# Two heads' attention scores at a time on the two halves of TensorE's rows, in both layers of a two-layer tower

### What is the reference?

```python
# layer 0: 16 query heads of 64, 4 key heads, window of 128, a slope per head
q = rmsnorm(x @ wq.T, q_norm_w).reshape(b, s, 16, 64).transpose(0, 2, 1, 3)
k = rmsnorm(x @ wk.T, k_norm_w).reshape(b, s, 4, 64).transpose(0, 2, 1, 3)
k = jnp.repeat(k, 4, axis=1)
scores = jnp.einsum('bhqd,bhkd->bhqk', q, k) * scale + bias[None]   # bias: slope * distance, -inf outside
probs = softmax(scores)
# layer 1: 16 heads of 16, full attention
q, k = apply_rope(layer_norm(q), layer_norm(k))
attn = softmax(jnp.einsum('bqhd,bkhd->bhqk', q * 16 ** -0.5, k))
```

### What does the change do?

The scores of heads 2j and 2j+1 are computed together. The even head's matmuls contract over rows 0 to 63 and write bank 0, the odd head's over rows 64 to 127 and write bank 1; they are issued alternately. The shift's one-hot matmul is split in the same way, with a copy of the shift in rows 64 to 79 and a selector `identh` that has the unit in both halves. Layer 0's keys are kept once, in 12 slots in place of 16. In layer 1 the columns of q and k are permuted so that the two heads of a pair have their 16 rows in different halves; one masked key tile, by `pairmask`, serves both heads. The pair's first matmul waits until both banks have been read, and in layer 1 one exponential reads both banks. The stretches stay as many as before and the order strings are the same.

```diff
-        qk = sb("qk", [P, 16, TP])
+        qk = sb("qk", [P, 12, TP])
...
-                        m = mm(PS[0:tn, 5 + h % 3, kc:kc + kn], qkb[:, j, t0:t0 + tn],
-                               qkb[:, 8 + 4 * (h % 2) + g, k0:k0 + kn])
+                        m = mm(PS[0:tn, 5 + h % 3, kc:kc + kn], qkb[rows, j, t0:t0 + tn],
+                               qkb[rows, 8 + g, k0:k0 + kn])
...
             def att0(i):
-                def score(h):
-                    j, g = h // 2, h // 4
-                    if h >= 2:
-                        pe.wait_ge(biased0.sem, biased0.at(i, h - 1))
-                    for t in range(3):
+                halves = (slice(0, 64), slice(64, P))
+
+                def scores(j, tiles):
+                    if j and 0 in tiles:
+                        pe.wait_ge(biased0.sem, biased0.at(i, 2 * j))
+                    for t in tiles:
                         (q0, qn), c0 = QR0[t], QC0[t]
-                        o = PS[0:TT, h % 2, c0:c0 + qn]
-                        mm(o, qk[:, 8 + 4 * (h % 2) + g, t * TT:(t + 1) * TT], qk[:, j, q0:q0 + qn], True, False)
-                        m = mm(o, identb[:, h:h + 1].broadcast_to([P, TT]), shift0[:, q0:q0 + qn], False, True)
-                    m.then_inc(scores0.sem, 1)
+                        for s, rows in enumerate(halves):
+                            mm(PS[0:TT, s, c0:c0 + qn], qk[rows, 8 + j // 2, t * TT:(t + 1) * TT],
+                               qk[rows, j, q0:q0 + qn], True, False)
+                        for s, rows in enumerate(halves):
+                            h = 2 * j + s
+                            m = mm(PS[0:TT, s, c0:c0 + qn], identh[rows, h:h + 1].broadcast_to([64, TT]),
+                                   shift0[rows, q0:q0 + qn], False, True)
+                    if 2 in tiles:
+                        m.then_inc(scores0.sem, 1)
...
                     if j < 7:
-                        score(2 * j + 2)
+                        scores(j + 1, (0,))
                     yield
                     if j < 7:
-                        score(2 * j + 3)
+                        scores(j + 1, (1, 2))
                     yield
...
-                for h in range(H):
-                    c = h // 8
-                    if h >= 2:
-                        pe.wait_ge(probs1.sem, probs1.at(i, h - 1))
-                    pe.wait_ge(km_ready.sem, km_ready.at(i, h + 1))
-                    for t in range(2):
-                        o = PS[:, h % 2, 256 * t:256 * t + 256]
-                        mm(o, km[:, h % 4, t * P:(t + 1) * P], qr[:, c, 0:256], True, False)
-                        m = mm(o, identb[:, h:h + 1].broadcast_to([P, P]), shift1[:, 0:256], False, True)
-                    m.then_inc(scores1.sem, 1)
-                    yield
-                    if h % 4 == 1 and h > 4:
-                        context(h // 4 - 1)
+                def scores(n, t):
+                    if t == 0:
+                        if n:
+                            pe.wait_ge(probs1.sem, probs1.at(i, n))
+                        pe.wait_ge(km_ready.sem, km_ready.at(i, n + 1))
+                    for s, rows in enumerate(halves):
+                        mm(PS[:, s, 256 * t:256 * t + 256], km[rows, n % 4, t * P:(t + 1) * P],
+                           qr[rows, n // 4, 0:256], True, False)
+                    for s, rows in enumerate(halves):
+                        h = 2 * n + s
+                        m = mm(PS[:, s, 256 * t:256 * t + 256], identh[rows, h:h + 1].broadcast_to([64, P]),
+                               shift1[rows, 0:256], False, True)
+                    if t == 1:
+                        m.then_inc(scores1.sem, 1)
+
+                for n in range(8):
+                    scores(n, 0)
+                    yield
+                    scores(n, 1)
+                    yield
+                    if n % 2 == 0 and n:
+                        context(n // 2 - 1)
+                    yield
                     yield
...
-                for r0, n in ((0, 8), (64, 12)):
-                    A(qkb[r0:r0 + 64, n:n + 4, :], qk[r0:r0 + 64, n:n + 4, 0:T], ACT.Copy).then_inc(qk0_bf16.sem, 1)
+                A(qkb[:, 8:12, :], qk[:, 8:12, 0:T], ACT.Copy).then_inc(qk0_bf16.sem, 1)
...
-                for h in range(H):
-                    if h % 4 == 2 and h > 4:
-                        keep(h // 4 - 1)
+                for n in range(8):
+                    if n % 2 and n > 1:
+                        keep(n // 2 - 1)
                     yield
-                    act.wait_ge(scores1.sem, scores1.at(i, h + 1))
-                    if h >= 8:
-                        act.wait_ge(pv1.sem, pv1.at(i, h // 4 - 1))
-                    A(pr1[:, h % 8, :, :], PS[:, h % 2, :].rearrange("p (t n) -> p t n", t=2), ACT.Exp)\
-                        .then_inc(probs1.sem, 1)
+                    act.wait_ge(scores1.sem, scores1.at(i, n + 1))
+                    if n >= 4:
+                        act.wait_ge(pv1.sem, pv1.at(i, n // 2 - 1))
+                    A(pr1[:, 2 * n % 8:2 * n % 8 + 2, :, :], PS[:, 0:2, :].rearrange("p b (t n) -> p b t n", t=2),
+                      ACT.Exp).then_inc(probs1.sem, 1)
...
-                    for r, m in ((slice(0, P), n),) if n < 8 else ((slice(0, 64), n), (slice(64, P), n + 4)):
-                        V.scalar_tensor_tensor(qk[r, m, 0:T], qk[r, m, 0:T], qkw0[r, n:n + 1],
-                                               PS[r, 4 + n // 8, 0:T], ALU.mult, ALU.mult)\
-                            .then_inc(qk0_ready.sem, 1)
+                    V.scalar_tensor_tensor(qk[:, n, 0:T], qk[:, n, 0:T], qkw0[:, n:n + 1],
+                                           PS[:, 4 + n // 8, 0:T], ALU.mult, ALU.mult).then_inc(qk0_ready.sem, 1)
...
-                    dve.wait_ge(scores0.sem, scores0.at(i, h + 1))
+                    dve.wait_ge(scores0.sem, scores0.at(i, h // 2 + 1))
...
-                    V.tensor_scalar(km[:, h % 4, :], qr[:, 2 + c, 0:256], headmask[:, c, h:h + 1], None,
+                    V.tensor_scalar(km[:, n % 4, :], qr[:, 2 + n // 4, 0:256], pairmask[:, n % 4:n % 4 + 1], None,
                                     ALU.mult).then_inc(km_ready.sem, 1)
```

More of the change, by code:

```diff
@@ L218, in build_tower @@
         headmask = table("headmask", [P, C, H])
+        pairmask = table("pairmask", [P, 4])
         collect = table("collect", [P, 4, H])
@@ L238, in build_tower @@
         identb = sb("identb", [P, H], BF16)
+        identh = sb("identh", [P, H], BF16)
         w8b = sb("w8b", [P, C, 256], BF16)
@@ L275, in build_tower @@
         qks = sb("qks", [TT, 4, 6])
-        qkb = sb("qkb", [P, 16, T], BF16)
+        qkb = sb("qkb", [P, 12, T], BF16)
         vx = sb("vx", [TT, 3, KV, 64])
@@ L348, in build_tower @@
         qk0_wide = signal("qk0_wide", 1)
-        qk0_ready = signal("qk0_ready", 16)
-        qk0_bf16 = signal("qk0_bf16", 4)
+        qk0_ready = signal("qk0_ready", 12)
+        qk0_bf16 = signal("qk0_bf16", 3)
         rough0 = signal("rough0", H)
@@ L353, in build_tower @@
         max0_turned = signal("max0_turned", 1)
-        shift0_ready = signal("shift0_ready", 1)
-        scores0 = signal("scores0", H)
+        shift0_ready = signal("shift0_ready", 2)
+        scores0 = signal("scores0", 8)
         biased0 = signal("biased0", H)
@@ L383, in build_tower @@
         q1b_ready = signal("q1b_ready", 1)
-        kmb_ready = signal("kmb_ready", H)
-        km_ready = signal("km_ready", H)
+        kmb_ready = signal("kmb_ready", 8)
+        km_ready = signal("km_ready", 8)
         rough_last = signal("rough_last", 2)
@@ L391, in build_tower @@
         max1_turned = signal("max1_turned", 1)
-        shift1_ready = signal("shift1_ready", 2)
+        shift1_ready = signal("shift1_ready", 3)
         slast_ready = signal("slast_ready", 1)
@@ L395, in build_tower @@
         last_probs = signal("last_probs", 2)
-        scores1 = signal("scores1", H)
-        probs1 = signal("probs1", H)
+        scores1 = signal("scores1", 8)
+        probs1 = signal("probs1", 8)
         pv1 = signal("pv1", 4)
@@ L484, in build_tower @@
         tail_chain = sem("tail_chain")
-        SETUP_DVE = 48
+        SETUP_DVE = 47
         SETUP_ACT = 4
@@ L767, in first @@
                     if h % 8 == 0:
-                        pe.wait_ge(qk0_bf16.sem, qk0_bf16.at(i, 3 + h // 8))
+                        pe.wait_ge(qk0_bf16.sem, qk0_bf16.at(i, 2 + h // 8))
                     j, g = h // 2, h // 4
+                    rows = slice(64 * (h % 2), 64 * (h % 2) + 64)
                     if h >= 3:
@@ L782, in first @@
                 yield
-                pe.wait_ge(shift0_ready.sem, shift0_ready.at(i, 1))
+                pe.wait_ge(shift0_ready.sem, shift0_ready.at(i, 2))
                 yield
             def att0(i):
-                def score(h):
-                    j, g = h // 2, h // 4
-                    if h >= 2:
-                        pe.wait_ge(biased0.sem, biased0.at(i, h - 1))
```

(77 more changed lines are left out.)

### What did one profiled run look like?

How to read it: one execution, slowest core, us unless ns; L and a number is a source line. 1 busy time by engine, 2 the same in 40 slices (tenths; PEclk the granted TensorE clock), 3 DMA queues, 4 the chain that set the end, 5 groups by cost and what they waited for, 6 DMA issues and landing times.

```text
span 5518.9 us, 100998 instructions
## 1 busy us (share of the span) xinstructions
PE 4778.2 (87%) x35013; PEld 3527.6 (64%) x35013; DVE 3228.7 (59%) x11088; ACT 1640.3 (30%) x3617; POOL 754.0 (14%) x1764
## 2 busy tenths in 40 slices
PE   3788898898889889888898998899899888989847
PEld 2666666666666666666666666666666666666525
DVE  4465656656565665566566556565665656565442
ACT  1233332332333223333322333332233333323111
POOL 2111111101111110111111111111110111100000
PEclk8899999999999999999999999999999999999766
DMA  1000000000000000000000000000000000000000
GB/s 58 3 3 5 5 5 5 5 3 4 4 5 5 5 5 3 5 3 5 5 5 5 3 5 3 5 5 5 5 5 3 3 5 5 3 3 3 3 27 1
DMA packets 19062, 33.95 MB, mean 6 GB/s; under 512 B 3118, under 2 KB 12640, under 8 KB 17936
## 3 DMA queue, kind: packets, MB, share of 16 engines
q1 hardware_dynamic: 10128, 18.92, 1.0%
q10 hardware_dynamic: 8448, 8.42, 0.6%
HBM read 18.84 MB, written 8.50 MB: 5 GB/s over the span
## 4 chain that ended last, share of the span: by engine, by line
PE 69%; DVE 18%; issue 7%; ACT 4%; DMA 0%; SPq 0%; DVEq 0%; POOL 0%; ACTq 0%; POOLq 0%
PE PS L678 68%; DVE t_qk L1479 2%; DVE t_mtok L1609 2%; DVE t_qkb L1594 2%; DVE PS L1488 1%; ACT t_h L1166 1%; DVE t_sq L1540 1%; ACT t_qkb L1189 1%; DVE t_qr L1582 1%; PE PS L725 1%; ACT t_qkb L1193 1%; DVE t_mtok L1488 1%; ACT t_qk L1178 0%; DVE t_qkb L1550 0%; DVE t_sq L1549 0%
## 5 line engine op out<-in xcount | busy, mean ns | idle before, releaser
L678 PE MATMUL PS<-t_shift,t_identb 128*128 128x256 bf16 (+4 forms) x2592 | 656.8, 256 | 0.0
L678 PE MATMUL PS<-t_qr,t_km 128*128 128x256 f32 x2048 | 630.6, 408 | 1.1 <-issue 0.6
L678 PE MATMUL PS<-t_qkb 128*128 128x256 bf16 (+3 forms) x2560 | 403.6, 287 | 235.4 <-ACT t_qkb L1193 119.5
L678 PE MATMUL PS<-t_qk 128*86 128x214 f32 (+2 forms) x3072 | 606.3, 312 | 0.5 <-ACT t_shift L1197 0.5
L678 PEld LDWEIGHTS PS<-t_qkb 128*86 128x86 bf16 (+2 forms) x2560 | 222.1, 129 | 447.9 <-ACT t_qkb L1193 132.1
L1488 DVE CUSTOM_DVE_ANT_0 PS<-PS,t_biasq 86x86 f32<-86x86 f32 (+2 forms) x1536 | 436.6, 350 | 115.3 <-PE PS L678 115.1
L1502 DVE SCALAR_TENSOR_TENSOR t_att<-t_relm,PS 86x470 f32<-86x470 f32 x512 | 323.6, 637 | 236.3 <-PE PS L678 222.7
L1206 ACT ACTIVATE t_att<-t_att 86x470 f32<-86x470 f32 x512 | 301.5, 589 | 478.2 <-DVE t_att L1502 478.2
L678 PEld LDWEIGHTS PS<-t_qk 128*86 128x86 f32 x3072 | 388.9, 161 | 81.9 <-issue 16.4
L678 PEld LDWEIGHTS PS<-t_qr,t_km 128*128 128x128 f32 x2048 | 340.9, 203 | 111.7 <-issue 29.7
L1271 ACT ACTIVATE t_att<-PS 128x512 f32<-128x512 f32 x512 | 300.9, 594 | 254.5 <-PE PS L678 252.0
(11 more groups left out here) (306 smaller groups left out, 8875.9 us busy)
## 6 DMA issues: line engine op xcount, KB each, us to landing
t_img<-in_x SPq DMA_DIRECT2D x32, 256.0 KB, 2.6
out_tokens<-t_osb ACTq DMA_DIRECT2D x32, 172.0 KB
out_tokens<-t_osb ACTq DMA_DIRECT2D x32, 85.0 KB
t_wq<-in_wq SPq DMA_DIRECT2D x1, 1024.0 KB
t_wo<-in_wo SPq DMA_DIRECT2D x1, 1024.0 KB
t_wq<-in_ew SPq DMA_DIRECT2D x1, 1024.0 KB, 6.8
t_wo<-in_ew SPq DMA_DIRECT2D x1, 1024.0 KB, 8.9
t_biasq<-in_ew SPq DMA_DIRECT2D x1, 1024.0 KB, 12.1
```

Of the source, the lines that this page charges most:

```text
L678: return pe.matmul(o, l, r, start=start, stop=stop, skip_group_check=loose)
```

### What were the times without the change?

| what | value |
| --- | --- |
| time, median of 3 runs (lowest to highest) | 5521.37 us (5514.07 to 5523.19) |
| profiled execution: its time, its span | 5520.75 us, 5518.9 us |
| TensorE matmul busy | 4778.2 us (87%) |
| TensorE weight load busy | 3527.6 us (64%) |
| VectorE busy | 3228.7 us (59%) |
| ScalarE busy | 1640.3 us (30%) |
| GpSimd busy | 754.0 us (14%) |
| chain that ended last | TensorE 69%, VectorE 18%, issue 7%, ScalarE 4% |

### What was expected?

The prediction took TensorE's own order of work to set the time at both score stages. It summed 5521 - 407 - 60 + 96 to about 5155 us, between 4990 and 5400, with faster at 0.88.

### Faster or slower?

The edit cost 0.92% of the run time.

The changed kernel takes 5571.1 us (median of 4 runs, 5562.47 to 5577.84), the kernel before 5520.62 us (4 runs): the ratio is 1.0092, with a 95% interval from 1.0075 to 1.011. It is slower by 0.9%.

The account below looks back on a forecast made before the run.

Parts of the forecast that it names:

- If the two row halves run side by side, a pair costs what a head cost: Score matmuls of both layers on TensorE: overlapping halves would take away half of 1070 us.
- the rival of no overlap: Score matmuls: row halves do not overlap, leaving only added drain waits and the 60 us; about 5560 us, slower given 0.09.
- A pair at 0.62 of two heads, a gain of 407 us: Scores of both layers on TensorE: a pair estimated at 0.62 of two heads' time, minus 407 us.
- its own price of 0.13 us a weight load: Layer 1 scores: 0.13 us per weight load, so a pair's 12 loads per two key tiles nearly fill the halved time.
- 60 us from fewer normalisations and copies before the rough scores: Before layer 0's rough scores: half of TensorE's 119.5 us wait for ScalarE's bf16 copies goes, minus 60 us.
- 3 us an image for draining both banks, 96 us: Between pairs in both layers: both banks must drain before the next pair; 3 us an image, plus 96 us.

### Why was the prediction wrong?

**The main cause.** The change does what it was thought to do to TensorE's work, and TensorE's clock takes the gain back. The clock has two levels, 1.2 and 2.4 GHz, and the profile gives its mean as a share of the higher: 0.917 before, 0.830 after. Counted as if all at full clock, the work fell by 498 us; the time at half clock rose from 916 to 1891 us, which costs 487 us; idle time rose by 52 us. That leaves the 0.9% by which the kernel became slower.

That the rows at work bear on the clock was shown by leaving the matmuls, their order and their number alone and cutting only the rows: with layer 1's exact scores on the 64 rows that hold the head, one head after the other as before, the granted clock fell from 0.917 to 0.853 and the time rose by 7.9%, at TensorE's work within 36 us of before and less idle time. With 32 rows the clock was 0.825 and the time 8.8% longer. (A small copy of the shift came with it; TensorE waited 1.2 us in all for it on 64 rows.) So the rows of zeros were not free of effect: with them the clock stayed up, without them it fell, and the slower clock lies on the path that sets the end.

The change takes the rows of zeros out in another way: it fills them with the second head. While pairs of layer 1 run, the clock holds: a stretch of 36.8 us with them, both halves at work, ran wholly at 1.00, where single heads on 64 rows took the clock to 0.53 over 14.5 us. So the split of the array as such does not lower it. From the first to the last exact score of layer 1, on average over 24 images from the middle of each trace, 4.0 of 39.1 us were at half clock in the changed kernel, 6.3 of 47.6 us before, and 21.7 of 57.1 us with single heads on 64 rows. The changed kernel loses its clock elsewhere: from the first to the last exact score of layer 0 (13.9 us an image at half clock, before 1.8) and in the remaining part of the loop (31.6 us, before 11.4). What the trace shows there is that a pair lasts half as long as the two heads did: after the same 2 us of matmuls of 8 columns, two heads on full rows (2.20 us) were followed by full clock, one pair (1.17 us) by half clock. That this shorter stretch of full-array work is what lowers the clock is argued from these rows and from the kernels with cut rows; dense matmuls added to the changed kernel raised its clock from 0.830 to 0.876, which fits, but no run isolates it.

**"If the two row halves run side by side, a pair costs what a head cost"**: right, and the rival of no overlap was wrong; its 5560 us lies near the measured 5571 us by luck. Four passes of 256 columns on two halves took 0.60 us, as two passes on the whole array did. The Trainium skill, "TensorE: Matmul & The Clock Gate", section "Part 3: Packing small matmuls — row/col tiling", says that matmuls on distinct row groups run at the same time; the trace agrees.

**A pair at 0.62 of two heads, a gain of 407 us**: too cautious. By its own price of 0.13 us a weight load, the 12 loads of a pair's two key tiles would take 1.6 us and not "nearly fill" the halved 1.08 us but exceed it. The runs show no such bound: counted from each matmul's start to the next, half-clock time at half weight, the exact scores with their shifts went from 1145 to 652 us, 0.57. The rough scores, which the change also puts on two halves and which the prediction left out of its sum, gave 59 us more, and all other matmuls took 54 us more; together these make the 498 us.

**60 us from fewer normalisations and copies before the rough scores**: about right. The 235.4 us of idle time that the page gives ahead of the rough scores mix both layers. Kept apart, layer 0's rough scores show this before and after:

```profile
L678 PE MATMUL PS<-t_qkb 128*86 128x86 bf16 x512 | 124.9, 244 | 147.0 <-ACT t_qkb L1193 119.5 <-DVE t_mtok L1488 27.5
```

```profile
L680 PE MATMUL PS<-t_qkb 64*86 64x86 bf16 x512 | 85.9, 258 | 83.4 <-DVE t_mtok L1509 56.0 <-ACT t_qkb L1213 27.0
```

The wait for ScalarE's copies fell by 92.5 us, the wait for VectorE's row maxima rose by 28.5 us, and 63.6 us less idle time is left.

**3 us an image for draining both banks, 96 us**: about right as a wait, but the wait is not its whole price. In the changed kernel TensorE is idle for 84.1 us behind layer 0's bias operations and for 20.1 us behind layer 1's exponential, 104 us together:

```profile
L680 PE MATMUL PS<-t_qr,t_km 64*128 64x256 f32 x2048 | 351.8, 435 | 21.3 <-ACT t_att L1293 20.1
```

With the new order and waits alone, on full rows, the kernel took 5748.57 us, 3.9% more than before: in its profile idle time grew by 115 us, and another 111 us went to the half clock, a term that the sum did not have.

**The step that failed**: the sum took every duration at the clock that the kernel before had been granted, so it had no term for the clock. The runs showed 487 us there. The page before already showed that this clock is not given: 0.917 on average, 916 us at half clock. The new order and waits account for 223 of the 975 us by which the time at half clock grew, if they act in the changed kernel as they do on full rows; the remainder came with the taking out of array work. Each layer shows it alone: layer 1 changed alone took 5527.83 us, no different from before, with 258 us less work and 213 us more lost to the half clock; layer 0 changed alone took 5543.93 us with 234 us less work and 218 us more lost.

The Trainium skill, "TensorE: Matmul & The Clock Gate", section "What's actually happening", says that the gate follows how busy TensorE has been of late. Here busy time alone does not suffice: with layer 1's single heads on 64 rows TensorE was busy for 9.25 of 9.50 us and the clock then fell, where in the same stretch before, on full rows, it was busy for 9.06 of 9.50 us and the clock held. The measurement decides: at about the same busy share, the matmuls on fewer rows were granted the lower clock.

**What stays open.** Whether the change would gain if the order of the work kept dense stretches between the sparse ones was not tried; the order strings were left as they are in every run. Dense filler in 29 places an image raised the clock from 0.830 to 0.876, but added 595 us of work and got back 219 us from the clock and 78 us from idle time, so it ended at 5835.87 us.

### What carries over to other kernels?

Before a change that takes work off TensorE, read the granted clock of the profile, stretch by stretch, and put a term for it into the sum: busy time that is removed may come back as the same work at half clock. Take what the half clock cost, at most (1 - clock) x span, out of the busy time before concluding that a packing of matmuls "did not work"; here it worked, with the exact scores at 0.57 of their time. Zero-padded rows look like waste, but here the clock fell when they went. Where packing them away pays, these runs do not show; stretches in which the work around them is dense are where one would try first.

### What did the runs show of the hardware that was not expected?

The granted clock fell to half while TensorE was busy without a gap: in the changed kernel after 2 us of 8-column matmuls and one pair of scores, for the next 20.8 us, all of them busy. Cutting 3072 of 35013 passes (layer 1's exact scores, 2048, and their shifts, 1024) from 128 rows to 64, with no pass removed, cost 7.9%.

Layer 1's first tile of a pair, behind the same matmuls on the whole array (`t_h,t_ones`), takes longer: 0.70 us, where the first tile on full rows took 0.59 us before. The tile that follows it takes 0.60 us in both.

```profile
2584.23 0.70 PE L680 MATMUL PS<-t_qr,t_km 64*128 64x256 f32 x4
```

```profile
2561.09 0.59 PE L678 MATMUL PS<-t_qr,t_km 128*128 128x256 f32 x2
```
